# Context values as contractions of 128, 128 and 32 rows; two transposes issued one chunk sooner

## The chip, the cores and the metric

One Trainium2 chip, all 8 cores. Each core computes 16 of the 128 sequences from start to end, with its own copy of the weights; the cores exchange nothing. The metric is the device time of the slowest core in microseconds (us).

## The reference, cut to what matters

Rows `x` are 128 sequences x 64 tokens x 128 features; a context of 64 tokens x 96 features goes with each sequence. Two layers follow each other:

```
x  = attn(ln1(x), ln1(x), wq1, wk1, wv1, wo1) + bo1 + x     # self: 16 heads of 64
x  = attn(ln2(x), ctx,    wq2, wk2, wv2, wo2) + bo2 + x     # cross: v = ctx @ wv2.T, 96 -> 16*64
x  = gelu_gated_ffn(ln3(x)) + x                             # 128 -> 2*512 -> 128
out = attn(x, ctx, Wq, Wk, Wv, Wo) + x                      # last: 8 heads of 128, key mask
out = layernorm(out) * gamma + beta
```

The values of the cross and of the last attention are one product per 128 context tokens: the context block (96 features x 128 tokens) times the value weights (96 x 1024), written as two halves of 512 columns. In the last attention the value and output weights are folded into one 96 x 1024 matrix.

## The kernel before

A core's 16 sequences are four groups of four (256 rows each). The program is a list of steps `v` from -2 to 13, one for each group of each attention: SELF is v = 0 to 3, CROSS v = 4 to 7, LAST v = 8 to 11. A step has two units, `u = 2v + p` with p = 0, 1, of two sequences (128 rows) each, and four slots s = 0 to 3; slots 0 and 1 belong to p = 0, slots 2 and 3 to p = 1. In slot 0 or 2 TensorE does the scores of unit u, then some of the projections of the next step; in slot 1 or 3 the output projection of an earlier step (p = 1 only), the transposes of the softmaxed rows of unit u - 1 (`turn`), further projections for step v + 1 (`query`, numbered k = 0 to 7, or 0 to 2 for LAST), the two halves of the unit's values (`value`), for steps 6 to 9 the feed-forward of an earlier group, and the weighted sums over the values of unit u - 1 (`heads_out`).

Precision is kept by splitting operands in two parts, `hi` and `lo` (both stored as fp32r); a product is three matmuls, hi\*lo + lo\*hi + hi\*hi, in one accumulation (`matmul3`, L248 to L252). A matmul over 96 rows of context therefore covers 96 of the array's 128 rows, three times for each half of the values.

All projections and transposes go through a ring of four PSUM banks (`ps_ring`). The order of uses is written out by hand in `first_half` and `second_half` (L173 to L206), and use n may start when use n - 4 has been copied out (`ring_empty`). The other engines walk the same lists: ScalarE copies out most queries, the first turn and all values, makes the `hi` parts, and does exp and gelu; VectorE makes the `lo` parts, takes maxima and sums, copies the second turn, and copies query k = 1 of LAST; GpSimd normalizes the probabilities (`weigh`), adds biases and makes some `lo` parts of weights. `head` and `ffn_head` are the transposes of layer-normed rows for the next group of an attention and of the feed-forward: TensorE transposes, VectorE scales and shifts (L936), ScalarE writes the `hi` part (L817), VectorE the `lo` part (L951, L943).

Softmax of unit u is: VectorE maximum (L1088) and subtraction (L1095), ScalarE exp (L847), VectorE sum and reciprocal (L1100, L1102), GpSimd multiply (L1229), then the turn. "Late" steps are v = 7 to 11. All DMAs are issued by SyncE; GpSimd issues none.

Of the kernel before, what the change touches and what calls it, by code (L numbers as in the profile page):

```python
# [14 lines left out]
P = 128  # L15
# [152 lines left out]

def value_uses(u):
    return [("value", u, h) for h in range(2)] if unit_attn(u) else []  # L170
# [94 lines left out]
def build(nc, t, out):  # L265
    with ExitStack() as stack:
# [28 lines left out]
        kt = sb("kt", [P, ROWS])  # L295
        ct = hi_lo("ct", [P, ROWS])
        smax = sb("smax", [P, 2, 16])
# [21 lines left out]
        wo_raw = sb("wo_raw", [P, 8, D])  # L319
# [9 lines left out]
        raw_a, raw_b = first[:, COLS:COLS + 24 * P], sb("raw_b", [P, 24 * P])  # L329
# [8 lines left out]

        raw_self = raw_a[:, :].rearrange("p (k n) -> p k n", k=24)
        raw_cross = raw_b[:, :].rearrange("p (k n) -> p k n", k=24)  # L340
# [22 lines left out]
        out_sent = sem("out_sent")  # L363
        ident_ready, const_ready, mask_step = sem("ident_ready"), sem("const_ready"), sem("mask_step")
# [50 lines left out]
        def split_job(job):  # L415
            name, c = job
            if name == "ctx":
                part = slice(512 * c, 512 * c + 512)
                return kt[0:CD, part], ct[0][0:CD, part], ct[1][0:CD, part]
            if name == "wg":  # L420
                return (w[:, 4 * c:4 * c + 4, :] for w in (wg_raw, *wg_t))
            if name in ("wo1", "wo2"):
                return (w[:, 4 * c:4 * c + 4, :] for w in (wo_raw, *wo_t["self" if name == "wo1" else "cross"]))
            at, rows = PART[name] + 4 * c, P if name == "q" else CD
            return (w[0:rows, at:at + 4, :] for w in (raw_cross, *w_split["cross"]))
# [31 lines left out]
        def _(sp):  # L457
# [22 lines left out]
            for name, at, rows in (("wq2", 0, P), ("wk2", 8, CD), ("wv2", 16, CD)):  # L480
                sp.dma_start(raw_cross[0:rows, at:at + 8, :], chunks(name)).then_inc(cross_loaded, 16)
# [28 lines left out]
        def _(pe):  # L510
# [141 lines left out]

            def heads_out(u):
# [58 lines left out]
            for v in STEPS:  # L712
                f = ffn_group(v)
                for s in range(4):
                    p, u = s // 2, 2 * v + s // 2
                    q, ffn = fills(v, p), p == 1 and f is not None
                    if s % 2 == 0:
# [5 lines left out]
                        if late(v):  # L723
                            if p == 0 and attn(v + 1) is LAST:
                                head(("head", v + 1))
                            if p == 1:
                                for use in value_uses(u):
                                    values(use)
                                    if v == LAST_STEP:

                                        turn(("turn", u - 1 + use[2], 0))
# [15 lines left out]
                    if late(v):  # L747
                        if p == 0:
                            for use in value_uses(u):
                                values(use)  # L750
# [3 lines left out]
                        for use in q:  # L754
                            queries(use)
                        if p == 0 and f is not None:
                            head(("ffn_head", f))
                    else:
                        for use in q[2:3]:
                            queries(use)  # L760
                        if unit_attn(u):
                            values(("value", u, 0))
                        if p == 0 and f is not None:
                            head(("ffn_head", f))
                        if ffn:
                            gate_or_up(("up", f, 0))
                            gate_or_up(("up", f, 1))
                        for use in q[3:4]:
                            queries(use)
                        if unit_attn(u):  # L770
                            values(("value", u, 1))
                    if p == 1 and attn(v + 2) in (SELF, CROSS):
# [42 lines left out]
        def _(act):  # L815
# [57 lines left out]
            for v in STEPS:  # L873
                f = ffn_group(v)
                for s in range(4):
# [6 lines left out]
                    for use in second_half(v, s) if s % 2 else first_half(v, s):  # L882
# [12 lines left out]
                        if use == ("value", u, 0) and gated and s == 3:  # L895
# [305 lines left out]
        def _(pool):  # L1201
# [34 lines left out]

            for v in STEPS:
                for s in range(4):
# [63 lines left out]
```

## Time and profile before

| | us |
|---|---|
| median of 3 runs | 232.45 (232.18 to 233.71) |
| the profiled execution, device time | 232.21 |
| its span, first to last instruction, slowest core (6) | 230.1 |
| spans of the 8 cores | 229.1 to 230.1 |
| mean granted TensorE clock of the cores | 0.995 to 0.999 |
| VectorE / ScalarE / GpSimd busy | 171.2 / 161.9 / 86.6 |

The device time is the span and about 2.1 us around it. The eight cores run the same program and lie within 1.0 us of each other. A busy TensorE is not the same as a TensorE at its peak, since matmuls are pipelined: the spacing of the starts, not the duration of one, tells what one costs in a stream.

### The profile page before, as it was taken

The numbers are of one execution on the slowest core, as the hardware profiler recorded it, in microseconds if no ns is written. First come the engines' busy times: TensorE is split into PE (matmuls) and PEld (weight loads), VectorE is DVE, ScalarE is ACT, GpSimd is POOL, SyncE is SP. The second block draws the span as 40 slices with busy tenths as digits, with TensorE's granted clock in tenths as the row PEclk, the third lists the DMA queues.
The fourth block names the chain that finished last, engine by engine and source line by source line (L and its number), as shares of the span: only waits on it lengthen the run. The fifth ranks groups of instructions, "written<-read, shape, count | busy, mean of one in ns | idle before, by whom it ended". The sixth has DMA issues, their size and how long they took to land.

```text
span 230.1 us, 8778 instructions; the slowest of 8 cores (229.1 to 230.1 us)
## 1 busy us (share of the span) xinstructions
PE 219.2 (95%) x3812; PEld 201.8 (88%) x3812; DVE 171.2 (74%) x358; ACT 161.9 (70%) x289; POOL 86.6 (38%) x94
## 2 busy tenths in 40 slices
PE   7799999999999999999999999998999999999991
PEld 7688999999998999999899799987998998998780
DVE  2767978588779858958977964779779367768885
ACT  2558987788677668686867778589658738937581
POOL 2018858636443230642444230407045032031352
PEclk9999999999999999999999999999999999999998
DMA  6677344034004000000000000000000000000001
GB/s 141 118 256 177 123 116 74 4 91 142 3 19 170 3 3 0 3 3 4 4 3 3 3 3 0 3 3 3 0 3 4 0 3 4 0 3 23 3 15 56
DMA packets 5767, 9.15 MB, mean 40 GB/s; under 512 B 1473, under 2 KB 3521, under 8 KB 5730
## 3 DMA queue, kind: packets, MB, share of 16 engines
q1 hardware_dynamic: 5730, 8.60, 13.8%
q8 instruction: 30, 0.49, 0.8%
q14 instruction: 7, 0.06, 0.1%
HBM read 8.07 MB, written 0.52 MB: 37 GB/s over the span
## 4 chain that ended last, share of the span: by engine, by line
PE 81%; DVE 10%; issue 4%; ACT 3%; POOL 1%; POOLq 0%; DVEq 0%; ACTq 0%
PE ps_ring L250 14%; PE ps_ring L252 12%; PE ps_ring L251 12%; PE ps_ring L701 10%; PE ps_o L664 7%; PE ps_ring L633 6%; PE ps_s L607 6%; PE ps_ring L561 3%; PE ps_s L622 3%; PE ps_o L513 2%; PE ps_ring L530 2%; DVE smax L1088 2%; PE ps_o L684 2%; PE ps_ring L537 2%; DVE prob L1095 1%
## 5 line engine op out<-in xcount | busy, mean ns | idle before, releaser
L1229 POOL TENSOR_TENSOR prob<-prob,ssum 128x1024 f32<-128x1024 f32 (+1 forms) x24 | 38.8, 1618 | 81.0 <-DVE ssum L1102 81.0
L817 ACT ACTIVATE qk<-ps_ring 128x512 f32<-128x512 f32 (+1 forms) x77 | 45.7, 595 | 20.6 <-PE ps_ring L252 18.4
L847 ACT ACTIVATE prob<-prob 128x1024 f32<-128x1024 f32 (+1 forms) x24 | 22.0, 916 | 11.2 <-DVE prob L1095 11.1
L817 ACT ACTIVATE vt<-ps_ring 128x512 f32<-128x512 f32 x48 | 27.8, 596 | 2.7 <-PE ps_ring L252 1.3
L1100 DVE TENSOR_REDUCE ssum<-prob 128x16 f32<-128x1024 f32 (+1 forms) x24 | 24.7, 1029 | 6.1 <-ACT prob L847 6.1
L1088 DVE TENSOR_REDUCE smax<-ps_s 128x16 f32<-128x1024 f32 (+1 forms) x24 | 25.0, 1041 | 5.0 <-PE ps_s L607 3.4
L1095 DVE TENSOR_TENSOR prob<-ps_s,smax 128x1024 f32<-128x1024 f32 (+1 forms) x24 | 25.1, 1044 | 0.7
L1007 DVE TENSOR_TENSOR ot_lo<-ps_o,ot_hi 128x512 fp32r<-128x512 f32 x32 | 20.5, 683 | 2.1 <-ACT ot_hi L817 2.0
L633 PE MATMUL ps_ring<-ident,prob 128*128 128x128 f32 x160 | 21.5, 273 | 0.0
L250 PE MATMUL ps_ring<-xt_hi,w_self_lo 128*128 128x256 f32 x64 | 19.1, 299 | 2.0 <-DVE xt_lo L951 1.2
L664 PEld LDWEIGHTS ps_o<-pt,vt 64*64 64x64 f32 x1024 | 16.6, 134 | 4.3 <-issue 4.3
L664 PE MATMUL ps_o<-pt,vt 64*64 64x64 f32 x1024 | 18.7, 221 | 0.3 <-DVE ot_lo L1007 0.3
L633 PEld LDWEIGHTS ps_ring<-ident,prob 128*128 128x128 f32 x160 | 18.1, 140 | 0.7 <-POOL prob L1229 0.3
L817 ACT ACTIVATE ot_hi<-ps_o 128x512 fp32r<-128x512 f32 x32 | 17.3, 595 | 1.5 <-PE ps_o L664 1.4
L607 PE MATMUL ps_s<-qk 64*64 64x64 f32 x1024 | 18.1, 219 | 0.0
L1214 POOL TENSOR_TENSOR varp<-moments,eps 128x2 f32<-128x2 f32 x12 | 2.4, 196 | 41.6 <-DVE moments L970 41.6
L252 PE MATMUL ps_ring<-xt_hi,w_self_hi 128*128 128x256 f32 x64 | 17.9, 280 | 0.0
L251 PE MATMUL ps_ring<-xt_lo,w_self_hi 128*128 128x256 f32 x64 | 17.9, 279 | 0.0
L607 PEld LDWEIGHTS ps_s<-qk 64*64 64x64 f32 x1024 | 16.6, 135 | 0.7 <-issue 0.5
L817 ACT ACTIVATE pt<-ps_ring 128x512 f32<-128x512 f32 x25 | 14.8, 597 | 3.2 <-PE ps_ring L633 2.8
L936 DVE TENSOR_SCALAR ps_ring<-ps_ring,raw_a 128x256 f32<-128x256 f32 x12 | 6.6, 551 | 11.9 <-PE ps_ring L530 11.9
L250 PEld LDWEIGHTS ps_ring<-xt_hi,w_self_lo 128*128 128x128 f32 x64 | 12.0, 188 | 3.1 <-DVE w_self_lo L1054 1.0
(145 smaller groups left out, 631.0 us busy)
## 6 DMA issues: line engine op xcount, KB each, us to landing
wo_raw<-in_wo SPq DMA_DIRECT2D x2, 512.0 KB, 6.3
raw_a<-in_wqk SPq DMA_DIRECT2D x3, 256.0 KB, 5.4
raw_a<-in_wv SPq DMA_DIRECT2D x1, 512.0 KB, 5.9
raw_b<-in_wq SPq DMA_DIRECT2D x1, 512.0 KB, 6.7
raw_a<-in_wq SPq DMA_DIRECT2D x1, 512.0 KB, 4.9
raw_b<-in_w_geglu SPq DMA_DIRECT2D x1, 512.0 KB, 4.0
raw_b<-in_wo SPq DMA_DIRECT2D x1, 512.0 KB, 5.1
kt<-in_ctx SPq DMA_DIRECT2D x1, 384.0 KB, 3.7
```

The costliest lines, as they stand in the source:

```text
L250: pe.matmul(out, w_lo, v_hi, start=True, stop=False)
L251: pe.matmul(out, w_hi, v_lo, start=False, stop=False)
L252: return pe.matmul(out, w_hi, v_hi, start=False, stop=True)
L607: mm = pe.matmul(ps_s[64 * c:64 * c + 64, r * HALF + (2 * m + e) * SEQ:r * HALF + (2 * m + e + 1) * SEQ], qk[part, par, 2 * m + c, at:at + ...
L633: last = pe.transpose(ring_bank(use)[:, m * P:(m + 1) * P], prob[:, u % 2, at:at + P], ident[:, :])
L664: mm = pe.matmul(ps_o[64 * r:64 * r + 64, e * HALF + j * SEQ:e * HALF + (j + 1) * SEQ], vt[part, u % 2, h * 64:(h + 1) * 64], pt[part, u % ...
L701: last = pe.matmul(ps, wo[w][:, j, :], ot[o][:, j, :], start=(count == 0), stop=(count == 23))
L817: return act.activation(dst, src, ACT.Copy)
L1088: dve.tensor_reduce(top, ps, AX_X, ALU.max).then_inc(max_done, 1)
L1095: dve.tensor_tensor(p, ps, top.unsqueeze(2).to_broadcast([P, a.heads, SEQ]), ALU.subtract).then_inc(shifted, 1)
L1100: dve.tensor_reduce(total, p, AX_X, ALU.add).then_inc(sum_done, 1)
L1229: pool.tensor_tensor(p, p, ssum[:, u % 2, 0:a.heads].unsqueeze(2).to_broadcast([P, a.heads, SEQ]), ALU.mult).then_inc(prob_ready, 1)
```

## The change

Values of a context unit. For units of CROSS and LAST other than the very last one, hi and lo parts are stacked, so that the 3 x 96 = 288 contraction rows of a half become 128 + 128 + 32:

- `ct[0]` (hi of the context) holds in rows 96 to 127 its own rows 0 to 31; the matching rows of the weights' hi buffer hold the weights' lo rows 0 to 31.
- new buffers `ct_mid` and `values_mid` hold hi rows 32 to 95 against lo rows 32 to 95, and lo rows 0 to 63 against hi rows 0 to 63.
- the last 32 rows (lo rows 64 to 95 against hi rows 64 to 95) stay where they are for the first half and are copied to rows 96 to 127 for the second half.

So a unit has four matmuls of 128 rows and two of 32, on array rows 64 to 95 and 96 to 127, into the two banks of the two halves; all are 512 columns wide. Before it has six of 96 rows. The stacking is done by 12 DMAs within the core's memory, issued from GpSimd's queue: four for the context at the end of step 2, four for CROSS's weights at the end of step 3, four for LAST's folded weights at the end of step 5 (each set 768 KB). TensorE waits for the first two sets ahead of unit 8's values and for the third ahead of unit 16's.

Order. Both halves of a paired unit are now next to each other in the ring, ahead of `ffn_head`, the gated parts and query k = 3 or 7, where they had query and feed-forward work between them in steps 4 to 6. `head` of group 1 (issued in step -1) stands one chunk sooner, ahead of query k = 7, and `ffn_head` of the late steps ahead of the second query. In step 6, exp of unit 13 waits until both halves of the values are copied out. Query k = 1 of the first LAST group is copied out by ScalarE instead of VectorE.

Memory. To make room, `wo_raw` shares the place of `gate_t`, and the raw value weights of CROSS share that of `hidden`; the DMAs from HBM keep their order and their waits.

```diff
+def paired(v):
+    return attn(v) is not None and attn(v).ctx
@@ second_half
-        uses = ffn + q if p == 1 else val + q + ffn
+        uses = ffn + q if p == 1 else val + q[0:1] + ffn + q[1:2]
+    elif paired(v):
+        uses = q[2:3] + val + ffn + q[3:4]
...
-        uses.append(("head", v + 2))
+        uses.insert(1 if v + 1 == SELF.first else len(uses), ("head", v + 2))
@@ on_act
-            return use[2] != 1
+            return use[2] != 1 or use[1] == LAST.first
@@ build
+        ct_mid = sb("ct_mid", [P, ROWS], F32R)
+        mid_cross = sb("mid_cross", [P, 8, P], F32R)
+        values_mid = {"cross": mid_cross, "last": wo_t["self"][0]}
@@ tensor engine
+            def paired_values(u):
+                v, p = divmod(u, 2)
+                a = attn(v)
+                if u == 2 * CROSS.first:
+                    pe.wait_ge(ctx_packed, 16 * 4)
+                    pe.wait_ge(packed[a.name], 16 * 4)
+                if u == 2 * LAST.first:
+                    pe.wait_ge(packed[a.name], 16 * 4)
+                hi, lo = values_parts(a)
+                at = tokens(v, 2 * p, 2)
...
+                for h in range(2):
+                    use = ("value", u, h)
+                    ring_empty(pe, use)
+                    pe.matmul(ring_bank(use)[:, :], ct[0][:, at], half(hi, h), start=True, stop=False)
+                    pe.matmul(ring_bank(use)[:, :], ct_mid[:, at], half(values_mid[a.name], h), start=False, stop=False)
+                for h, w in ((0, hi), (1, lo)):
+                    rows = slice(64 + 32 * h, 96 + 32 * h)
+                    pe.matmul(ring_bank(("value", u, h))[:, :], ct[1][rows, at], half(w[rows, :, :], h), start=False, stop=True)\
+                        .then_inc(ring_done, 1)
@@ scalar engine
-                        if use == ("value", u, 0) and gated and s == 3:
+                        if use == ("value", u, 1 if paired(v) else 0) and gated and s == 3:
                             exps(u)
@@ gpsimd
+            def pack(v):
+                if v == CROSS.first - 2:
+                    pool.wait_ge(split_low, SPLIT_AT[("v", 1)] + 1)
+                    pool.dma_start(ct[0][CD:P, :], ct[0][0:32, :]).then_inc(ctx_packed, 16)
+                    pool.dma_start(ct[1][CD:P, :], ct[1][64:CD, :]).then_inc(ctx_packed, 16)
+                    pool.dma_start(ct_mid[0:64, :], ct[0][32:CD, :]).then_inc(ctx_packed, 16)
+                    pool.dma_start(ct_mid[64:P, :], ct[1][0:64, :]).then_inc(ctx_packed, 16)
+                a = {CROSS.first - 1: CROSS, CROSS.first + 1: LAST}.get(v)
...
+                    ring_read(pool, LAST_FOLDS)
+                    ring_filled(pool, ("proj", CROSS.first - 1))
...
+                    if s == 3:
+                        pack(v)
```

## Rows read from the trace of the kernel before

**Rows 1.** The page, busy time, share and instructions of each engine.

```profile
PE 219.2 (95%) x3812; PEld 201.8 (88%) x3812; DVE 171.2 (74%) x358; ACT 161.9 (70%) x289; POOL 86.6 (38%) x94
```

**Rows 2.** The page, shares of the chain that ended last.

```profile
PE 81%; DVE 10%; issue 4%; ACT 3%; POOL 1%; POOLq 0%; DVEq 0%; ACTq 0%
```

**Rows 3.** Timeline (start, us, engine, line, op), TensorE: unit 8's first values, next query.

```profile
89.39 0.40 PE L250 MATMUL ps_ring<-w_cross_hi,ct_lo 96*128 96x512 f32 x1
...
90.10 0.28 PE L250 MATMUL ps_ring<-xt_hi,w_cross_lo 128*128 128x256 f32 x1
```

**Rows 4.** Timeline, TensorE: from whole array to 64x64 tiles and back.

```profile
91.28 0.39 PE L252 MATMUL ps_ring<-w_cross_hi,ct_hi 96*128 96x512 f32 x1
91.59 1.16 PE L664 MATMUL ps_o<-pt,vt 64*64 64x64 f32 x64
92.57 1.11 PE L607 MATMUL ps_s<-qk 64*64 64x64 f32 x64
93.62 0.38 PE L250 MATMUL ps_ring<-xt_hi,w_cross_lo 128*128 128x256 f32 x1
93.84 0.28 PE L251 MATMUL ps_ring<-xt_lo,w_cross_hi 128*128 128x256 f32 x1
93.95 0.28 PE L252 MATMUL ps_ring<-xt_hi,w_cross_hi 128*128 128x256 f32 x1
```

**Rows 5.** Timeline, TensorE: scores of LAST, 97 rows and 64 columns.

```profile
209.25 1.15 PE L622 MATMUL ps_s<-kt,qk 97*64 97x64 f32 x32
...
210.34 0.50 PE L250 MATMUL ps_ring<-w_self_hi,ct_lo 96*128 96x512 f32 x1
```

**Rows 6.** Timeline, three engines: step 6, slot 1.

```profile
127.89 0.68 DVE L928 COPY pt<-ps_ring 128x512 f32<-128x512 f32 x1
128.12 0.41 PE L530 MATMUL ps_ring<-ident,xrow 128*128 128x128 f32 x2 [0.17 <-DVE xrow L980]
128.46 0.58 ACT L817 ACTIVATE qk<-ps_ring 128x512 f32<-128x512 f32 x1
128.63 0.38 PE L250 MATMUL ps_ring<-xt_hi,w_cross_lo 128*128 128x256 f32 x1
130.23 1.16 PE L664 MATMUL ps_o<-pt,vt 64*64 64x64 f32 x64
```

**Rows 7.** Timeline, three engines: unit 13, from its first values to its turn.

```profile
140.49 0.60 ACT L817 ACTIVATE vt<-ps_ring 128x512 f32<-128x512 f32 x1
142.40 1.06 ACT L847 ACTIVATE prob<-prob 128x1024 f32<-128x1024 f32 x1
145.08 1.90 POOL L1229 TENSOR_TENSOR prob<-prob,ssum 128x1024 f32<-128x1024 f32 x1 [10.77 <-DVE ssum L1102]
147.85 1.04 PE L633 MATMUL ps_ring<-ident,prob 128*128 128x128 f32 x8
```

**Rows 8.** Timeline, three engines: step 7, from unit 14's values on.

```profile
151.48 1.07 ACT L817 ACTIVATE vt<-ps_ring 128x512 f32<-128x512 f32 x2
155.82 1.33 DVE L928 COPY qk<-ps_ring 96x512 f32<-96x512 f32 x2
156.33 1.57 ACT L834 ACTIVATE gate_t<-ps_ring,raw_a 128x256 f32<-128x256 f32 x4
157.21 0.50 PE L250 MATMUL ps_ring<-w_cross_hi,ct_lo 96*128 96x512 f32 x1 [0.97 <-DVE qk L928]
164.83 1.16 PE L664 MATMUL ps_o<-pt,vt 64*64 64x64 f32 x64
```

**Rows 9.** Timeline, ScalarE: copies of LAST, units 18 and 20.

```profile
190.92 1.07 ACT L817 ACTIVATE vt<-ps_ring 128x512 f32<-128x512 f32 x2
...
212.53 0.59 ACT L817 ACTIVATE pt<-ps_ring 128x512 f32<-128x512 f32 x1
```

**Rows 10.** Timeline, GpSimd: idle after step 3.

```profile
91.87 0.20 POOL L1214 TENSOR_TENSOR varp<-moments,eps 128x2 f32<-128x2 f32 x1 [9.15 <-DVE moments L970]
```

**Rows 11.** Timeline, TensorE: first query of group 1.

```profile
16.95 0.35 PE L250 MATMUL ps_ring<-xt_hi,w_self_lo 128*128 128x256 f32 x1 [0.52 <-DVE xt_lo L951]
```

More of the change, by code:

```diff
@@ L328, in build @@
         first = sb("raw_a", [P, COLS + 24 * P])
-        raw_a, raw_b = first[:, COLS:COLS + 24 * P], sb("raw_b", [P, 24 * P])
+        raw_a, raw_b = first[:, COLS:COLS + 24 * P], sb("raw_b", [P, 16 * P])
         norm_cols, cols = first[:, 0:len(NORM_COLS)], first[:, BIAS_COL:BIAS_COL + 2 * FC]
@@ L363, in build @@
         out_sent = sem("out_sent")
+        ctx_packed, packed = sem("ctx_packed"), {"cross": sem("cross_packed"), "last": sem("last_packed")}
         ident_ready, const_ready, mask_step = sem("ident_ready"), sem("const_ready"), sem("mask_step")
@@ L424, in split_job @@
             at, rows = PART[name] + 4 * c, P if name == "q" else CD
-            return (w[0:rows, at:at + 4, :] for w in (raw_cross, *w_split["cross"]))
+            raw = raw_values[:, 4 * c:4 * c + 4, :] if name == "v" else raw_cross[:, at:at + 4, :]
+            return (w[0:rows, :, :] for w in (raw, *(s[:, at:at + 4, :] for s in w_split["cross"])))
         def self_split(n):
@@ L479, in _ @@
             sp.dma_start(kt[0:CD, :], t["ctx"]).then_inc(ctx_loaded, 16)
-            for name, at, rows in (("wq2", 0, P), ("wk2", 8, CD), ("wv2", 16, CD)):
-                sp.dma_start(raw_cross[0:rows, at:at + 8, :], chunks(name)).then_inc(cross_loaded, 16)
+            for name, dst in (("wq2", raw_cross[:, 0:8, :]), ("wk2", raw_cross[0:CD, 8:16, :]), ("wv2", raw_values[0:CD, :, :])):
+                sp.dma_start(dst, chunks(name)).then_inc(cross_loaded, 16)
             sp.wait_ge(scores_done, scores_total(2))
@@ L725, in _ @@
                                 head(("head", v + 1))
-                            if p == 1:
+                            if p == 1 and v == LAST_STEP:
                                 for use in value_uses(u):
                                     values(use)
-                                    if v == LAST_STEP:
-                                        turn(("turn", u - 1 + use[2], 0))
+                                    turn(("turn", u - 1 + use[2], 0))
+                            elif p == 1 and paired(v):
+                                paired_values(u)
                         else:
@@ L747, in _ @@
                     if late(v):
-                        if p == 0:
-                            for use in value_uses(u):
-                                values(use)
+                        if p == 0 and paired(v):
+                            paired_values(u)
                         if ffn:
@@ L753, in _ @@
                             gate_or_up(("up", f, 1))
-                        for use in q:
+                        for use in q[0:1]:
                             queries(use)
@@ L757, in _ @@
                             head(("ffn_head", f))
+                        for use in q[1:2]:
+                            queries(use)
                     else:
@@ L760, in _ @@
                             queries(use)
-                        if unit_attn(u):
+                        if paired(v):
+                            paired_values(u)
+                        elif unit_attn(u):
                             values(("value", u, 0))
@@ L767, in _ @@
                             gate_or_up(("up", f, 1))
+                        if p == 1 and v + 1 == SELF.first:
+                            head(("head", v + 2))
                         for use in q[3:4]:
                             queries(use)
-                        if unit_attn(u):
+                        if unit_attn(u) and not paired(v):
                             values(("value", u, 1))
-                    if p == 1 and attn(v + 2) in (SELF, CROSS):
+                    if p == 1 and attn(v + 2) in (SELF, CROSS) and v + 1 != SELF.first:
                         head(("head", v + 2))
```

19 lines of the change are left out of this document (17 added, 2 removed).

## The prediction

> **What bounds the kernel now.** I read the page's busy times first: TensorE is busy for 95% of the span, the next engine for 74% [rows 1]. The chain that ended last runs for 81% through TensorE and for 10% through VectorE [rows 2]. So a matmul taken out of the stream is worth its spacing, as long as the engines that copy the ring's banks out keep up. I then went through the timeline from step 4 on, and looked for the places where TensorE does not run back to back. The reader should see three kinds: changes of the array's tile shape [rows 4], a bank that is copied out late [rows 6, 8], and the end, where from 212.53 us on ScalarE and VectorE lead [rows 9].
>
> **Values, the matmuls.** A half of a unit is three matmuls, and the next query starts 0.71 us after the first of them [rows 3]: 0.235 us for each 512-column matmul, 1.41 us for a unit. The count of array rows does not enter: 128-row and 96-row matmuls follow each other there with no gap. After the change there are four matmuls of 128 rows (4 x 0.235) and two tails of 32 rows. There are 15 such units, 8 to 22.
>
> What the two tails cost is the open number. The trace has no 32-row matmul, and no pair of fp32r matmuls beside each other. Three bounds:
> - Beside each other: 64 matmuls of 64x64 on two row halves and two column halves take 1.05 us [rows 4], and 32 of 97x64, on column halves alone, take 1.09 us [rows 5]. Twice the matmuls in the same time: the row halves run beside each other. Two tails on separate row groups, into separate banks, would by this cost 0.235 us together, with perhaps 0.01 us between their starts. The unit saves 0.23 us.
> - Beside each other, but with a change of tile shape. Going into 64x64 tiles the next start comes after 0.31 us instead of 0.235 us (0.08 more); the 64 scores before the way out take 1.05 us to the next start where the 64 of L664 before them take 0.98 us, of which some 0.05 us is their own way in, so 0.07 to 0.12 us for the way out; and the first whole-array matmul holds the next one for 0.22 us instead of 0.11 us (0.10 more) because its weights were not loaded ahead [rows 4]. If the tails' own weights are late in the same way, that is another 0.10 us. Sum 0.35 to 0.40 us, say 0.37. The unit then costs 0.14 us more than before.
> - One after the other: two more 0.235 us instead of one; the unit saves nothing, or costs 0.37 us with the shape change.
>
> I take the first. The changes of shape that the trace shows all change the columns from 128 to 64, while the tails keep 128 columns and only use fewer rows; and the one change of rows alone that it has, 96 to 128, is free [rows 3]. That is the nearest row, though not a near one, and the second bound stays as the main rival.
>
> **What of it reaches the end.** I retimed each unit against its timeline, with the ring rule (use n needs the bank of use n - 4) and with a saving of 0.23 us. What is new besides the saving: both halves complete together, 1.18 us after the first start instead of at 0.71 and 1.41 us (or later, with a query between).
> - Units 8 to 11 (steps 4, 5): no bank is late, ScalarE has the copies out before the next use. 4 x 0.23 = 0.92 us.
> - Unit 12: TensorE waits for the turn's bank (copied out 127.89 to 128.57) and so starts the last query at 128.63 [rows 6]. After the change `ffn_head` waits for that bank (128.6), the last query for the bank of the query before (128.46 + 0.58 = 129.04), and no value stands behind it: 6 x 0.117 us (24 matmuls of 256 columns take 2.82 us in the chain of waits) and 0.09 us for the switch give 129.85 against 130.23 [rows 6]. Gain 0.39 us.
> - Units 13 to 15: exp of unit 13 stands behind both copies. It moves from 142.40 to about 143.3, GpSimd's multiply ends at 147.9 instead of 146.98, and the turn, at 147.85 [rows 7], loses the 0.23 us saved and some 0.05 us. Then in step 7 query k = 1 stands where `ffn_head` stood and waits until the first values of unit 14 are out (about 152.05 [rows 8]): 0.45 us later. Against that, ScalarE copies this query out right away, so that the wait of 0.97 us at 157.21 for VectorE's copy (155.82 to 157.15) goes [rows 8]. What is late next is the gate's bank: ScalarE does 1.2 us of new copies ahead of it, so the gelus move from 156.33 to about 157.5, and the output projection waits for the first of them until 158.4 instead of starting at 158.7. By 164.83 [rows 8] TensorE is 0.2 us ahead for all three units.
> - Units 16 to 20: 0.20, 0.23, 0.05, 0.23, 0.23 us. Unit 18 gets the small figure since query k = 1 needs the bank of the first values, copied out from 190.92 on [rows 9]. Sum 0.94 us.
> - Unit 21: its first half was copied out early and its second half then; now both come at once, and the copy of the turn behind them, at 212.53 [rows 9], on which exp of unit 21 and the whole end hang, comes 0.25 us later. Unit 22's values lie beside the softmax of the end and count nothing.
>
> Sum: 0.92 + 0.39 + 0.20 + 0.94 - 0.25 = 2.2 us.
>
> **The other edits.** `head` of group 1 one chunk sooner: before, TensorE waits at 16.95 for its lo part [rows 11]. A chunk is 6 x 0.117 = 0.70 us, but ScalarE's copy of query k = 7 now stands behind the head's hi part, which stands behind VectorE's scaling; the last quarter of the scores waits for that copy until about 16.8, so that the first query of group 1 starts at about 17.1. Cost 0.15 us; bounds -0.5 (all of its wait goes) and +0.5. `ffn_head` sooner is in the units above. The 12 DMAs: GpSimd's queue is idle for 9.15 us after step 3 [rows 10], 5.6 and 4.3 us after steps 2 and 5, and behind each idle time the multiply has more than 4 us before its turn, so I cost their issue at nothing; uncovered it would be up to 1 us at step 5. The wait that the change adds at unit 8 has queries, the sums of unit 7 and the scores of unit 9 queued behind it on TensorE. CROSS's weights can be issued from 82.7 us on (91.87 - 9.15 [rows 10]) and are wanted at 89.39 [rows 3], 6.7 us later; 768 KB in four DMAs at the 4 to 8.6 us that 384 to 512 KB took from issue to landing (the page's DMA issues) may fit or miss by 2 us. I take 0, bounds 0 and 2 us. The moved raw buffers change no wait: they are read until 103 us and written over from 134 us on.
>
> Sum 2.2 - 0.15 = 2.05 us. The profiled execution took 232.21 us (span 230.1 and 2.1 around it), so 230.2; the median of the runs lies 0.24 us higher, so **230.4 us**.
>
> **The rivals.**
> 1. **The tile shape change is paid for rows too** (slower). Every visible change of shape costs on both ways [rows 4]; for it speaks that there is no exception among them, against it that none is of rows alone. Each counting pair goes from -0.23 to +0.14 us. Units 12, 14 and 15 don't count, as their time is set by late banks: 11 x 0.37 = 4.1 us, so 230.4 + 4.1 = 234.5 us. It decides from 2.05 / 11 = 0.19 us per pair on. The Trainium skill, "TensorEngine Tiling (Array Packing)", Tiling Modes, Key Properties, has this rule: changing the tiling mode, not just the tile, drains TensorE, and 32x128 is a mode of its own there; by that rule this rival is the forecast, and rows 4 agree with it as far as they go.
> 2. **The change doesn't do what it says: the tails run one after the other**, without a shape cost. 11 x 0.235 = 2.6 us less: 233.0 us. Nothing in the trace shows fp32r matmuls beside each other; with a shape cost as well 237 us.
> 3. **The bank waits give way.** If ScalarE and VectorE follow TensorE better than I retimed, all of 14 x 0.23 + 0.39 us arrives: 228.9 us.
> 4. **The DMAs are late at unit 8**, or sit in GpSimd's queue behind VectorE: 231.5 to 232.5 us. The Trainium skill, "SBUF — State Buffer", SBUF: two separate sides, says that VectorE in a two-port mode locks GpSimd out of writing its descriptors, which would push the landing later; no row here has a DMA of GpSimd.
>
> **How the numbers follow.** Forecast 0.46, rival 1 0.24, rival 2 0.10 (with the shape cost 0.04 more), rival 3 0.10, rival 4 0.06. The range reaches from rival 3 to rival 1: 228.9 to 234.5, leaving out the 237 and the outer half of the ends. 1% is 2.3 us, about what a measurement can tell from no change: faster is below 230.1, slower above 234.8. The forecast lies just inside; with its own range of 229.4 to 231.4 it gives 0.2 to faster, rival 3 gives 0.09: 0.29. Slower: 0.10 from rival 1, 0.04 from both costs together, 0.01 else: 0.15. Same: 0.56.
>
> **What the profile after would show.** The first tail starts 0.235 us after the fourth matmul of its unit and the second some 0.01 us behind it, and the next whole-array matmul 0.24 us after that: the first bound. More than 0.3 us ahead of the tails, and 0.2 us for the matmul behind them: rival 1. 0.235 us between the tails: rival 2. TensorE idle ahead of unit 8's values, released by a DMA: rival 4. VectorE's copy at 155.82 gone and the wait at 157.21 with it, a turn of unit 13 waiting for GpSimd, the copy of unit 20's turn later against the scores of unit 21: the retiming. I am wrong above all if the price of the tails is wrong, for it counts eleven times.

## The result and the profile after

| | before | changed |
|---|---|---|
| time, median of 7 runs each (us) | 232.25 (232.12 to 233.71) | 233.96 (233.82 to 234.61) |
| ratio of the times | | 1.0069, interval 1.0046 to 1.0091 |
| span of the profiled execution | 230.1 | 231.8 |
| spans of the 8 cores | 229.1 to 230.1 | 231.3 to 231.8 |

The changed kernel is slower by 0.7%, inside the range of 228.9 to 234.5 us and on the other side of no change from the forecast of 230.4 us. On another chip, beside runs of before, it came out at 1.0104 (1.0089 to 1.012). In some kernels below single executions ran at a lower granted clock and took over 250 us; the ratios and the medians of cores leave these out, the medians of times do not.

The changed kernel's page, busy times and then the shares of the chain, against [rows 1, 2]:

```profile
PE 221.5 (96%) x3812; PEld 198.5 (86%) x3812; DVE 169.8 (73%) x356; ACT 162.8 (70%) x291; POOL 92.8 (40%) x106
...
PE 80%; DVE 9%; ACT 5%; issue 3%; POOL 2%; POOLq 0%; DVEq 0%; ACTq 0%
```

TensorE has as many instructions as before and is busy for 2.3 us more, and it is still the chain. So the loss is in its stream. Unit 8's values on the slowest core (timeline, TensorE), against [rows 3]:

```profile
89.59 0.40 PE L695 MATMUL ps_ring<-w_cross_hi,ct_hi 128*128 128x512 f32 x1
89.83 0.39 PE L696 MATMUL ps_ring<-mid_cross,ct_mid 128*128 128x512 f32 x1
90.06 0.39 PE L695 MATMUL ps_ring<-w_cross_hi,ct_hi 128*128 128x512 f32 x1
90.29 0.40 PE L696 MATMUL ps_ring<-mid_cross,ct_mid 128*128 128x512 f32 x1
90.62 0.50 PE L699 MATMUL ps_ring<-w_cross_hi,ct_lo 32*128 32x512 f32 x1
90.62 0.49 PE L699 MATMUL ps_ring<-w_cross_lo,ct_lo 32*128 32x512 f32 x1
91.05 0.39 PE L258 MATMUL ps_ring<-xt_hi,w_cross_lo 128*128 128x256 f32 x1
91.27 0.28 PE L259 MATMUL ps_ring<-xt_lo,w_cross_hi 128*128 128x256 f32 x1
```

Read the starts. Four whole matmuls stand 0.235 us apart. The two tails start in the same hundredth of a microsecond, so they do run beside each other. But they start 0.33 us after the fourth (0.10 more than a spacing), the next whole matmul comes 0.43 us after them (0.20 more), and it holds its successor for 0.22 us instead of 0.12 (0.10 more). The unit's values take 1.46 + 0.10 = 1.56 us where the six matmuls before took 1.41: 0.15 us more. This is what the prediction named for rival 1, with its price of 0.14. The weight loads (timeline, PEld) show the delay from the other side:

```profile
90.06 0.19 PEld L696 LDWEIGHTS ps_ring<-mid_cross,ct_mid 128*128 128x128 f32 x1
90.61 0.18 PEld L699 LDWEIGHTS ps_ring<-w_cross_hi,ct_lo 32*128 32x128 f32 x1 [0.36 <-issue]
91.04 0.19 PEld L258 LDWEIGHTS ps_ring<-xt_hi,w_cross_lo 128*128 128x128 f32 x1 [0.24 <-issue]
```

In the stream the weights of a matmul are loaded while the one before it runs (at 90.06 for the matmul at 90.29). Those of the first tail, and those of the first whole matmul behind the tails, are loaded only 0.01 us ahead of their own matmul.

**Where the time went, unit by unit.** From the timelines of all cores I took the time from the start of one unit's scores to the start of the next unit's, the median over the 8 cores, and subtracted that of before. A plus is time lost. The columns are the forecast; the changed kernel; the same with six whole matmuls in place of four and two tails (run e3); with five whole ones and no tails (e4); and with the tails one after the other (e5):

```
units      forecast  changed    e3 six   e4 five  e5 serial
0 to 7       +0.15    +0.44     +0.66     +0.44     +0.47
8 to 11      -0.92    +0.63     +0.03     -0.71     +1.53
12           -0.39    -0.24     -0.23     -0.27     -0.23
13 to 15     -0.20    +0.04     -0.09     -0.38     +0.27
16 to 20     -0.94    +0.69     +0.19     -0.20     +1.84
21, 22       +0.25    +0.46     +0.01     +0.25     +0.61
sum          -2.05    +2.03     +0.57     -0.87     +4.49
```

In the changed kernel run again on another chip every unit agreed with this within 0.03 us. So this table is much sharper than the time of a whole run. Gaps that fall on single cores are not in it; they come with the transfers below. (In e3 they fell on most cores in unit 3: 0.23 us of its +0.66.) Of the 4.1 us between forecast and result, 2.9 us lie between the changed kernel and e4 (the tails), and 1.2 us between e4 and the forecast (the early head, and the rest of my retiming).

### The profile page after: what moved, and what is told of

It is laid out like the page before. It is cut to its first block, busy times and chain, and to the rows that moved or that the text cites. A ratio compares the mean times of both kernels' runs of the same rounds, so it can differ in the third digit from the quotient of the medians.

```text
span 231.8 us, 8792 instructions; the slowest of 8 cores (231.3 to 231.8 us)
## 1 busy us (share of the span) xinstructions
PE 221.5 (96%) x3812; PEld 198.5 (86%) x3812; DVE 169.8 (73%) x356; ACT 162.8 (70%) x291; POOL 92.8 (40%) x106
## 3 DMA queue, kind: packets, MB, share of 16 engines
q0 software_dynamic: 768, 2.36, 4.5%
## 4 chain that ended last, share of the span: by engine, by line
PE 80%; DVE 9%; ACT 5%; issue 3%; POOL 2%; POOLq 0%; DVEq 0%; ACTq 0%
PE ps_ring L258 11%; PE ps_ring L750 10%; PE ps_ring L259 9%; PE ps_ring L260 9%; PE ps_ring L657 7%; PE ps_o L713 7%; PE ps_s L631 5%; PE ps_ring L585 3%; PE ps_s L646 3%; PE ps_ring L695 3%; PE ps_ring L696 3%; PE ps_ring L699 2%; PE ps_o L537 2%; PE ps_ring L554 2%; DVE smax L1143 2%
## 5 line engine op out<-in xcount | busy, mean ns | idle before, releaser
L1284 POOL TENSOR_TENSOR prob<-prob,ssum 128x1024 f32<-128x1024 f32 (+1 forms) x24 | 38.7, 1616 | 80.4 <-DVE ssum L1157 80.4
L872 ACT ACTIVATE qk<-ps_ring 128x512 f32<-128x512 f32 (+1 forms) x79 | 46.9, 595 | 18.1 <-PE ps_ring L260 15.9
L872 ACT ACTIVATE vt<-ps_ring 128x512 f32<-128x512 f32 x48 | 27.0, 595 | 5.2 <-PE ps_ring L699 4.4
L872 ACT ACTIVATE xt_hi<-ps_ring 128x256 fp32r<-128x256 f32 x12 | 4.6, 384 | 15.1 <-PE ps_ring L554 10.9
L983 DVE COPY pt<-ps_ring 128x512 f32<-128x512 f32 x15 | 10.0, 668 | 6.6 <-PE ps_ring L657 6.6
```

The source lines that it names most:

```text
L872: return act.activation(dst, src, ACT.Copy)
L1284: pool.tensor_tensor(p, p, ssum[:, u % 2, 0:a.heads].unsqueeze(2).to_broadcast([P, a.heads, SEQ]), ALU.mult).then_inc(prob_ready, 1)
```

## The experiments

A time stands with its ratio to before on the same chip. "Median core" is the median of the spans of all cores in all runs of a kernel.

**The early head undone, and alone.**

```diff
@@ e1: the changed kernel
-        uses.insert(1 if v + 1 == SELF.first else len(uses), ("head", v + 2))
+        uses.append(("head", v + 2))
...
@@ e2: the kernel before, the other way round
```

> The changed kernel with one part undone: the head transposes of group 1 stand again behind query k = 7. Theory (the early head costs by itself): the scores of unit 0 wait for ScalarE's copy of query 7, unit 0's softmax is 0.5 us later, its turn waits for GpSimd; undone, everything from unit 2 on is 0.39 us earlier, 233.6 us against 233.96. Rival (the 0.39 us come from the later GpSimd or DMA work of the change, not from the head): no change, 233.96 us.

> The kernel before with that one part alone. Theory: +0.39 us, 232.6 us, with the first scores of unit 2 0.39 us later in the profile. The prediction's term was +0.15 us (232.4 us); the rival of no effect says 232.25 us.

Measured: e1 234.65 us, 1.0083 (1.0059 to 1.0107), median core 231.35 us, against 231.70 of the changed kernel. e2 233.18 us, 1.0019 (1.0005 to 1.0033), median core 230.30 against 229.90. Unit by unit it is clear: the interval from unit 1's to unit 2's scores is 0.44 us longer in e2 and 0.01 us in e1, and nothing else differs in e2. The early head costs 0.44 us. The times of the slowest core hid it in e1, where two cores of the profiled execution lost 0.97 us in another place (below). The changed kernel's timeline, several engines, shows the path:

```profile
15.31 0.93 PE L631 MATMUL ps_s<-qk 64*64 64x64 f32 x48
16.61 0.46 PE L631 MATMUL ps_s<-qk 64*64 64x64 f32 x16 [0.37 <-ACT qk L872]
17.00 0.38 PE L258 MATMUL ps_ring<-xt_hi,w_self_lo 128*128 128x256 f32 x1
17.22 1.23 DVE L1143 TENSOR_REDUCE smax<-ps_s 128x16 f32<-128x1024 f32 x1 [0.69 <-PE ps_s L631]
...
22.41 1.90 POOL L1284 TENSOR_TENSOR prob<-prob,ssum 128x1024 f32<-128x1024 f32 x1 [0.29 <-DVE ssum L1157]
24.37 0.88 PE L657 MATMUL ps_ring<-ident,prob 128*128 128x128 f32 x6 [0.20 <-POOL prob L1284]
```

and before:

```profile
16.72 1.21 DVE L1088 TENSOR_REDUCE smax<-ps_s 128x16 f32<-128x1024 f32 x1
...
21.91 1.90 POOL L1229 TENSOR_TENSOR prob<-prob,ssum 128x1024 f32<-128x1024 f32 x1 [0.29 <-DVE ssum L1102]
...
23.94 1.03 PE L633 MATMUL ps_ring<-ident,prob 128*128 128x128 f32 x8
```

The first query of group 1 starts at 17.00 instead of 16.95 [rows 11]: on TensorE the head costs next to nothing. The last quarter of the scores, though, waits for ScalarE's copy, the maximum of unit 0 is taken 0.5 us later, the whole softmax follows, and TensorE waits for GpSimd's multiply at 24.37.

**The tails.** e3 takes the changed kernel's order and transfers with six whole matmuls; e4 has five whole ones per unit: the last 32 rows of both halves are left out, and the fifth matmul takes the operands of the first one again (so its values are not the reference's); e5 puts the second tail on the first one's rows.

```diff
@@ e3, in paired_values
+                    matmul3(pe, ring_bank(use)[:, :], [c[0:CD, at] for c in ct], [half(w[0:CD, :, :], h) for w in (hi, lo)]).then_inc(ring_done, 1)
@@ e4: instead of the two tails
+                pe.matmul(ring_bank(("value", u, 0))[:, :], ct[0][:, at], half(hi, 0), start=False, stop=True).then_inc(ring_done, 2)
@@ e5
-                for h, w in ((0, hi), (1, lo)):
-                    rows = slice(64 + 32 * h, 96 + 32 * h)
+                for h, w in ((0, hi), (1, hi)):
+                    rows = slice(64, 96)
```

> The changed kernel, order, DMAs and waits as they are, but a unit's values are again six whole-array matmuls of 96 rows (both halves next to each other). Theory (the shape change of the tails is the cost, 1.56 us for a unit instead of 1.41): units 8 to 11 fall back to +0.00 each, the end is about 1.7 us earlier than in the changed kernel less what bank waits swallow: 232.4 to 232.8 us. Rival (the order of the ring, both halves copied out together, or the waits on the DMAs cost it): 233.5 us or more.

> The changed kernel with the two tails replaced by one whole-array matmul of 128 rows for the first half; the second half's tail is left out, and the first half's third matmul takes the first one's operands again, so the values are not the reference's. It has five passes and no change of shape, which is the price that the forecast put on the tails. Theory: the forecast failed by this price alone, so with it the retiming holds: 2.2 us less than before for the values and 0.39 us more for the head, 230.4 us. Rival (the bank waits would have swallowed the gain anyway): 231.5 us or more.

> The changed kernel with the second tail on the first one's array rows (64 to 95) and the first one's weights: the two tails can only run one after the other, everything else is as in the changed kernel (the second half's values lack its last 32 rows' proper term). Theory (the tails run beside each other and the unit pays for two changes of tile shape): the second tail starts 0.23 to 0.25 us behind the first instead of 0.003, each unit is 0.23 us longer, and over the eleven units that count the end comes some 2.5 us later than the changed kernel: about 236.4 us. Rival (the tails' execution is serial already and the trace shows only their start together): the same time as the changed kernel, 234.0 us.

Measured: e3 233.66 us, 1.0043 (1.0021 to 1.0065); e4 232.69 us, 1.0000 (0.9983 to 1.0017); e5 237.9 us, 1.0196 (1.0163 to 1.0229). (e5 computes the same values as the changed kernel after all, since rows 96 to 127 hold a copy of rows 64 to 95.)

By unit, e3's theory held: units 8 to 11 are back within 0.04 us of before. Its time is above the 232.4 to 232.8 us expected, with the early head, the order of the late steps and the gaps of unit 3 still in it. e4's theory fell: the forecast did not fail by the price of the tails alone, as e4 came out at 232.69 us and not at 230.4. e5's theory held: 2.5 us more than the changed kernel over the table.

The end of e4's and e5's value units, timeline of TensorE, one fence each:

```profile
90.61 0.39 PE L696 MATMUL ps_ring<-mid_cross,ct_mid 128*128 128x512 f32 x1
90.84 0.39 PE L697 MATMUL ps_ring<-w_cross_hi,ct_hi 128*128 128x512 f32 x1
91.07 0.28 PE L258 MATMUL ps_ring<-xt_hi,w_cross_lo 128*128 128x256 f32 x1
```

```profile
91.15 0.40 PE L696 MATMUL ps_ring<-mid_cross,ct_mid 128*128 128x512 f32 x1
91.47 0.73 PE L699 MATMUL ps_ring<-w_cross_hi,ct_lo 32*128 32x512 f32 x2
92.13 0.39 PE L258 MATMUL ps_ring<-xt_hi,w_cross_lo 128*128 128x256 f32 x1
```

A fifth whole matmul in place of the tails takes 0.23 us and the stream goes on at full pace: a unit is 1.15 us, against 1.56 with tails. That is 0.41 us for a change of rows alone, where my second bound had 0.37. On one row group the next matmul comes 0.66 us after the tails' start instead of 0.43: the units without a late bank grow by 0.21 to 0.25 us each. So the concurrency is real and worth 0.23 us a unit, and the change of shape takes 0.41 back. The pair costs 1.56 - 4 x 0.235 = 0.62 us where the two whole matmuls that it replaces cost 0.47; by these figures it would have to replace three (0.70) to gain. The changed kernel against e3 shows the mixed shapes alone: units 8 to 11, 13, 17, 19 and 20 cost 0.12 to 0.18 us more in the changed kernel, about 0.15 each.

**The query's copy on ScalarE alone, and the order of the late steps undone.**

```diff
@@ e6: the kernel before
-            return use[2] != 1
+            return use[2] != 1 or use[1] == LAST.first
@@ e8: the changed kernel
-        uses = ffn + q if p == 1 else val + q[0:1] + ffn + q[1:2]
+        uses = ffn + q if p == 1 else val + q + ffn
...
```

> The kernel before with one edit of the change, the copy of query k = 1 of the first fused group given to ScalarE. Theory (the gain that the changed order shows in unit 15 comes from this edit alone): TensorE's wait of 0.97 us at 157.2 us goes, the start of unit 16's scores comes 0.6 us sooner, 0.5 to 0.7 us of it is left at the end: 231.7 us. Rival (ScalarE then delays the gelus, and the output projection waits instead): no change, within 0.2 us of before.

> The changed kernel with the feed-forward head behind both queries again in the late steps, as before the change. With the changed order unit 14 cost 0.53 us more than before and unit 15 0.63 us less. Theory (both come from this order and from the query's copy on ScalarE together, and nearly cancel): the scores of unit 15 start 0.4 to 0.6 us sooner against unit 14's than in the changed kernel, those of unit 16 later by as much, the end within 0.2 us of the changed kernel. Rival (the query's copy alone makes unit 15's gain): unit 14 gives up its 0.53 us and unit 15 keeps its gain, the end comes 0.5 us sooner.

Measured: e6 232.87 us, 0.9996 (0.9976 to 1.0016), median core 229.90 as before. e8 235.12 us, 1.0112 (1.0091 to 1.0133), median core 231.80 against 231.70 of the changed kernel on that chip. By unit: e6 0.00 in unit 14 and -0.03 in unit 15; the changed kernel +0.53 and -0.65; e8 0.00 and +0.11. Unit 14's loss and unit 15's gain both go with the order, as e8's theory had it: the copy on ScalarE gives nothing without the order, and the two together 0.12 us. e6's theory fell: its time is its rival's, though the wait that came is another than the rival named. e6's timeline of step 7 (core 6), TensorE and then VectorE:

```profile
151.84 0.44 PE L530 MATMUL ps_ring<-ident,xrow 128*128 128x128 f32 x2 [0.33 <-ACT vt L817]
155.49 0.38 PE L250 MATMUL ps_ring<-fxt_hi,w_self_lo 128*128 128x256 f32 x1 [1.19 <-DVE fxt_lo L951]
```

```profile
155.01 0.42 DVE L951 TENSOR_TENSOR fxt_lo<-ps_ring,fxt_hi 128x256 fp32r<-128x256 f32 x1 [2.15 <-ACT fxt_hi L817]
155.35 1.21 DVE L1100 TENSOR_REDUCE ssum<-prob 128x16 f32<-128x1024 f32 x1
```

The wait of 0.97 us at 157.21 [rows 8] is gone, and one of 1.19 us stands 1.7 us ahead of it: ScalarE copies the query before it makes `fxt_hi`, VectorE waits for that with `fxt_lo`, and the gate's matmuls with it. The changed kernel puts `fxt_hi` ahead of the copy, and pays elsewhere:

```profile
152.83 0.38 PE L258 MATMUL ps_ring<-xt_hi,fold_qk_lo 128*128 128x256 f32 x1 [0.43 <-ACT vt L872]
...
159.25 0.36 PE L750 MATMUL ps_ring<-ot_hi,w_self_lo 128*128 128x256 f32 x1 [0.48 <-ACT gate_t L889]
```

**The transfers.** e7 moves the cross weights' four transfers one step sooner, on top of e1; e11 is the kernel before with the buffers and all twelve transfers, and nothing that waits for them.

```diff
@@ e7: the changed kernel with the head in its old place
-                a = {CROSS.first - 1: CROSS, CROSS.first + 1: LAST}.get(v)
+                a = {CROSS.first - 2: CROSS, CROSS.first + 1: LAST}.get(v)
@@ e11: the kernel before
+            def pack(v):
...
+                    if s == 3:
+                        pack(v)
```

> The changed kernel with the head of group 1 in its old place (as in the run with the head undone) and the packing of the cross weights issued one step sooner, right behind that of the context. In the run with the head undone, unit 8 cost 0.53 us against 0.17 us in the changed kernel. Theory (TensorE's 0.36 us more in unit 8 is time spent on the four transfers of the cross weights, landing late or taking TensorE's instructions' place): the loss in unit 8 falls to 0.15 us, the start of unit 9's scores comes 0.35 us sooner than in the run with the head undone, and the end with it: 233.6 to 234.2 us where that one had 234.65. Rival (unit 8's loss hangs on where the step's work falls, not on the transfers): unit 9 starts 0.53 us behind the kernel before, as with the head undone.

> The kernel before with the new buffers and GpSimd's twelve transfers between them, and nothing that reads or waits for them: order and matmuls are those of before. Theory (the transfers cost nothing on a typical core, but single cores lose up to 1 us in a gap of TensorE that no operation releases): median core as before, 229.9 us, slowest core 0.3 to 0.7 us later, so 233.2 to 233.5 us. Rival (the transfers are free, as the prediction had it): 232.9 us. Second rival (they slow all cores down, by the bandwidth of SBUF or GpSimd's time): median core later by 0.3 us or more.

Measured: e7 235.65 us, 1.0126 (1.0091 to 1.0161), median core 232.65 us, 1.3 us worse than e1. e11 233.06 us, 1.0030 (1.0015 to 1.0045), median core 229.70 us exactly as before, slowest core in the median run 230.85 against 230.0, as its theory had it.

e7's expectation rested on a misreading of mine, of medians over cores that had different gaps. Core by core, unit 8 takes 9.30 to 9.32 us on six cores of e1 and on all of the changed kernel, and 10.52 us on cores 0 and 2 of e1. The transfers land in time: the last is issued at 84.43 and takes 4.5 us (the changed kernel, timeline of GpSimd, then the DMA issues of that stretch),

```profile
82.84 0.60 POOL L1309 DMA_DIRECT2D w_cross_hi<-w_cross_lo  x1
...
84.43 0.54 POOL L1312 DMA_DIRECT2D mid_cross<-w_cross_hi  x1
```

```profile
mid_cross<-w_cross_hi POOLq DMA_DIRECT2D x1, 256.0 KB, 4.5
```

so it is there at 88.9 for the values at 89.59. The 10.52 us is a gap in TensorE with no releaser. It stands in e1 on core 0 as

```profile
83.57 0.90 PE L631 MATMUL ps_s<-qk 64*64 64x64 f32 x48
85.44 0.46 PE L631 MATMUL ps_s<-qk 64*64 64x64 f32 x16 [0.97 <-issue]
```

and in e7 at the same instruction on seven of the eight cores, 0.20 to 0.98 us long, for instance core 1:

```profile
82.85 0.90 PE L631 MATMUL ps_s<-qk 64*64 64x64 f32 x48
84.72 0.46 PE L631 MATMUL ps_s<-qk 64*64 64x64 f32 x16 [0.97 <-issue]
```

e7's transfers are over by 78.1 to 82.1 us, depending on the core, ahead of this gap. So it is not a wait for the data. Four cores of e7 have another one ahead of a query at 80.4 to 82.0 us, 0.27 to 1.13 us long, and all eight lose 0.9 to 1.8 us in units 7 and 8 together. So the same four transfers, issued one step sooner, cost the median core 1.3 us although no engine waits for their data. e11, with the changed kernel's places, costs nothing on a typical core and 0.85 us on the slowest of eight.

The traces show what the gaps go with. The page of the changed kernel lists, among its DMA queues, that of GpSimd's transfers (q0) and one of instructions (q8):

```profile
q0 software_dynamic: 768, 2.36, 4.5%
q8 instruction: 30, 0.49, 0.8%
```

From 20 us on, the traces of all runs have 39 gaps of TensorE of over 0.1 us without a releaser. Every one ends 1.3 to 1.7 us after the end of a packet of the instruction queues, and these packets are mostly 4 to 11 us apart. The gap of e7's core 1 above ends at 84.72; the DMA view of that core has this packet between 82.0 and 83.4 us, and none from there to 84.8:

```profile
q8 instruction: 1, 0.02, 6.0%
```

Before, the q8 packet that follows the one at 65 to 66 us starts at 72.4 to 73.3 us on all eight cores. In e11 it starts at 73.7 to 77.6 us, and the core where it is last (core 2) is the only one with a gap:

```profile
84.63 0.46 PE L623 MATMUL ps_s<-qk 64*64 64x64 f32 x16 [0.43 <-issue]
```

In e7 it starts at 77.0 to 79.1 us, and every core has a gap. So the transfers push these packets back, and TensorE stops where one is late enough. That it stops for want of its instructions is my reading of this; no run moves the packets alone.

**Versions that beat both.** e9 has e6's copy and, in unit 12 alone, both halves of the values ahead of `ffn_head`, all with before's six matmuls. e10 keeps that order and leaves the copy on VectorE, ahead of the sums of unit 14. e13 puts the sums behind the low part of the heads as well.

```diff
@@ e9: order of unit 12; e10, e13 the same, without the copy on ScalarE
+    elif f is not None:
+        uses = q[2:3] + val + ffn + q[3:4]
...
@@ e10, VectorE: in step 7 the sums stand behind the query's copy
-                        if not ffn:
+                        if not ffn and (v, s) != (LAST.first - 1, 1):
...
-                        if ffn:
+                        if ffn or (v, s) == (LAST.first - 1, 1):
@@ e13, VectorE: instead of the second line of e10
                             heads_low(done)
+                            if v == LAST.first - 1:
+                                for w in scored(v, 0):
+                                    sums(w)
```

> The kernel before with the copy of query k = 1 of the first fused group on ScalarE, and in unit 12 both halves of the values ahead of the feed-forward head, all with the six whole-array matmuls of before and without any packing. Theory (the two places where the changed kernel's order gained without its packing are independent): 0.25 us at unit 12 and 0.6 us at unit 15, 231.4 us, faster than both kernels. Rival (a late bank in units 13 or 14 swallows the first): as with the query alone.

> The kernel before with unit 12's values both ahead of the feed-forward head (0.4 us less on the median core by the run before this one), and the copy of query k = 1 of step 7 kept on VectorE but put ahead of the sums of exp of unit 14. Theory (the bank is late only because VectorE sums first; the sums have 3 us to spare): VectorE's copy starts at 154.4 us instead of 155.8, TensorE's wait of 0.97 us at 157.2 goes and no feed-forward head is late, 0.6 to 0.9 us less at unit 16 and at the end, median core 228.7 us, time 231.6 us. Rival (the output projection then waits for the gelus' bank as it did with the copy on ScalarE): as without this edit, 232.4 us.

> The kernel before with unit 12's values both ahead of the feed-forward head, the copy of query k = 1 of step 7 on VectorE ahead of the low part of unit 14's heads, and the sums of exp of unit 14 behind both. Theory (step 7 is bound by VectorE's 4.1 us of copy, sums and low part, which stand in one row between 154.1 and 158.5 us, so whichever of them is put last is the one that TensorE does not need; the sums are needed only by GpSimd and then at 160.6 us): TensorE's waits of 0.97 us at 157.2 and of 1.09 us at 158.8 are both gone, unit 16 starts 0.6 to 0.9 us sooner than with the copy alone moved, the median core ends at 228.8 us, the time is 231.2 us. Rival (the transposes of unit 14's probabilities then wait for GpSimd's multiply): within 0.2 us of the two runs before, 232.0 us.

| | time | ratio to before | unit 12 | unit 15 |
|---|---|---|---|---|
| e9 | 232.46 | 0.9979 (0.996 to 0.9998) | -0.24 | -0.03 |
| e10 | 231.99 | 0.9990 (0.9981 to 0.9999) | -0.24 | +0.11 |
| e13 | 231.20 | 0.9956 (0.9942 to 0.9970) | -0.24 | -0.71 |

e9's theory held for unit 12 and fell for unit 15, where it was e6's. e10's theory fell too: the wait of 0.97 us went, and the output projection waited 1.09 us for `ot_lo` (e10's timeline of core 6, TensorE, then VectorE).

```profile
158.76 0.39 PE L703 MATMUL ps_ring<-ot_hi,w_self_lo 128*128 128x256 f32 x1 [1.09 <-DVE ot_lo L1010]
```

```profile
154.47 1.39 DVE L931 COPY qk<-ps_ring 96x512 f32<-96x512 f32 x2
155.88 1.22 DVE L1103 TENSOR_REDUCE ssum<-prob 128x16 f32<-128x1024 f32 x1
157.14 0.25 DVE L1105 RECIPROCAL ssum<-ssum 128x16 f32<-128x16 f32 x1
157.42 1.29 DVE L1010 TENSOR_TENSOR ot_lo<-ps_o,ot_hi 128x512 fp32r<-128x512 f32 x2
```

That row of VectorE's work is the bound of step 7, and the sums are the only part of it that TensorE does not need soon. e13's VectorE in the same stretch (core 6):

```profile
153.44 1.39 DVE L931 COPY qk<-ps_ring 96x512 f32<-96x512 f32 x2
154.86 1.29 DVE L1010 TENSOR_TENSOR ot_lo<-ps_o,ot_hi 128x512 fp32r<-128x512 f32 x2
156.06 1.21 DVE L1103 TENSOR_REDUCE ssum<-prob 128x16 f32<-128x1024 f32 x1
```

No wait of TensorE is left in step 7 but the one of 0.34 us at 151.14, and the time is 231.2 us, as expected: 1.0 us less than before on the same chip, with no tails and no transfers. e9 and e10 are faster than before only just, by their intervals.

**The changed kernel once more.**

> The changed kernel once more, on the chip of the runs beside it. Theory and rivals alike: 1.8 us above before on the median core; on the slowest core 1.1 to 1.9 us above before, by how often a core has a gap. If the median core is under 1.5 us above before here, the chip matters and comparisons between calls are too fine.

Measured: 234.72 us, 1.0104 (1.0089 to 1.012), median core 231.70 against 229.70 for before: 2.0 us, the sum of the table, where 1.8 was expected. The slowest core is 2.5 us above before, more than the 1.1 to 1.9 expected; one core of the profiled execution has a gap of 0.70 us at 85.44.

## Why the prediction was wrong

- **Values, the matmuls.** The step that failed: "I take the first" bound, tails beside each other without a cost of shape. The concurrency was right (the tails start together, and e5 shows 0.23 us more when they can't). The cost of the shape was 0.41 us a pair instead of 0, and it counts in every unit whose time no late bank sets: 2.9 us between the changed kernel and e4. It came in the parts that the second bound listed: 0.10 on the way in, 0.20 around the tails, 0.10 for the weights of the next matmul. I had those rows [rows 4] and set them aside since 96 rows to 128 is free [rows 3]. But in both of those the array is whole, with unused rows; e3 and e4 run in that shape at full pace. The nearest rows for two tails on separate row groups were the ones with separate groups, [rows 4]. The Trainium skill, "TensorEngine Tiling (Array Packing)", Tiling Modes, lists 32x128 among its configurations and says under Key Properties that changing the mode drains TensorE; the rows above agree in both directions (0.10 us on the way in, 0.30 us on the way out and behind), and also with its next sentence, that tiles work in parallel.
- **Rival 1** was what happened: its price of +0.14 us a pair was measured at about +0.15. Its 234.5 us is 0.5 above the 233.96 that came out, and that nearness is in part luck: it put 4.1 us on the tails, which cost 2.9 against e4, and the 1.2 us that the rest of the retiming missed made up for that.
- **Units 8 to 11 and 16 to 20.** Even without the shape cost, e4 gains 0.71 and 0.20 us there, where I had 0.92 and 0.94. Units 8, 9, 11 and 19 give their 0.18 to 0.24. In units 10 and 16 TensorE waits 0.12 and 0.14 us for `ot_lo` (core 2), so that 0.09 us and nothing are left. Unit 17 gives 0.04: near 174.5 us seven of the eight cores have a gap of 0.16 to 1.44 us that nothing releases, and the one without it gains 0.26. Unit 20 gives 0.12. Unit 18 loses 0.19, and 0.20 in e3 with six matmuls; I had allowed 0.18 for a wait there, but in e3 (core 2) TensorE has no wait over 0.05 us there. The transposes of `ffn_head` now stand between two queries: the first matmul behind them holds the next for 0.22 us instead of 0.12, and the 64-row tiles start 0.21 us behind the last query where 0.12 is the spacing. Before, the transposes stood right ahead of those tiles.
- **Unit 12.** The right sign, -0.24 for -0.39. The same order with six matmuls gives the same (e3, e9, e13), so the gain is the order's and not the saving's.
- **Units 13 to 15.** +0.04 instead of -0.20. Right: the query behind `ffn_head` waits for the first values (until 152.83; forecast about 152.05), and the gelus then hold up the output projection. Wrong: that ScalarE's copy by itself takes the wait away. e6, e10 and e13 show that the step was bound by the row of VectorE's work, through one wait or another.
- **Unit 21.** The copies at once delay the turn: a loss of 0.25 us forecast, 0.25 measured in e4, and 0.45 with the shape cost.
- **`head` sooner.** +0.44 instead of +0.15. What I had timed, the first query at about 17.1, came at 17.00. The term left out was the softmax of unit 0, whose maximum waits for the last quarter of the scores.
- **The transfers.** On time, with 0.7 us to spare at unit 8, so rival 4 did not come, and free for a typical core in the changed kernel's places. The 0.85 us that the slowest core pays in e11 was in no bound of mine, nor was the 1.3 us of e7: I had looked only at who waits for the data.

Open: what else makes the gaps. They are up to 1.4 us long (e4), come at a few fixed instructions, and on other cores in each execution. Some stand near 40 us in e2, e6 and e9, which have no transfer of GpSimd's at all, and those of e4 near 174.5 us, long after the last one.

## What to carry to other kernels

Count a change of array shape, rows alone included, as about 0.4 us for going in and out (512-column fp32r matmuls here), and pack row tiles only where they replace more whole matmuls than that, or where the stream is in that shape anyway (which no run here tried). A wait that goes when its releaser is moved to another engine or place comes back at once if the work row behind it is the bound: list everything that this engine does between two of TensorE's needs, and put last the part that nobody needs yet. A transfer whose data no engine waits for may still cost: issue it, and then look at every core for gaps without a releaser. Where the metric is the slowest of eight cores, compare unit by unit inside the cores; that resolves 0.03 us where the times resolve 0.5.

## What the hardware did that I had not expected

- Two matmuls of 32 rows on separate row groups start within 0.01 us of each other and together hold TensorE for 0.43 us (changed kernel); on the same row group 0.66 us (e5).
- The first whole matmul behind the tails holds the stream for 0.22 us instead of 0.12, as behind the 64x64 tiles [rows 4].
- GpSimd's issue of one transfer inside the memory takes 0.50 to 0.72 us of its time. In the changed kernel 128 to 256 KB land 2.3 to 4.5 us after the issue for the weights and 6.6 to 8.2 us for the context; in e7, with eight issued in a row, 8.2 to 11.5 us.
- Twelve such transfers, 2.36 MB in all, leave the median core where it was and move the slowest core by 0.85 us (e11). With four of them one step sooner the median core loses 1.3 us (e7 against e1).
- Every gap of TensorE without a releaser, 39 in all traces, ends 1.3 to 1.7 us after a packet of the instruction queues.
